# Scan stages of a Mamba-style image model: later state sums, six product slots, image parked in DRAM

### Which function is being tuned?

```python
delta = softplus(dts @ w_dt + b_dt)             # per channel and pixel
def step(h, inp):                               # 4096 pixels, one after the other
    u_i, d_i, b_i, c_i = inp
    dA = jnp.exp(d_i[..., None] * A)
    h = h * dA + (d_i * u_i)[..., None] * b_i[:, None, :]
    y = jnp.einsum('gdn,gn->gd', h, c_i)        # sum over the 16 states
    return (h, y)
# the four directions are added, plus u * D; then norm, gate silu(z), output projection, residual
# layer 0: one delta, B and C for all four directions; layer 1: each direction has its own
```

### Which lines change?

- `H` moves into `xT`, the place of the image, and has 4 slots; `G` takes the space of the old `H` and `G` and has 6. The image is read from DRAM again after each scan stage (in 8 loads, one semaphore each); in layer 1 it is first written to DRAM, beside the front stage.
- `ysum` for pair n is placed one to two pairs later in TensorE's program than before; `keep_y` and the steps of the preparation are moved to other pairs, and the preparation is spread over two steps.
- The x projection and dt are done on two 64-column (64-row) halves of TensorE, 256 pixels each.
- In layer 0 the state is saved by ScalarE (an activation) in place of VectorE (a reduction). GpSimd makes 6 of 16 diagonals in place of 5 in layer 1.

```diff
-NA, NHS, NGS, NCS = 6, 3, 3, 4
+NA, NHS, NGS, NCS = 6, 4, 6, 4
+LAG = (1, 1, 1, 2, 2, 1, 1, 1, 1, 1, 2, 1, 2, 1, 2, 1)
...
-        H = whole("H").rearrange("p (n t) -> p n t", t=T)
-        G = whole("G").rearrange("p (n t) -> p n t", t=T)
+        H = xT[:, :].rearrange("p (n t) -> p n t", t=T)
+        G = arena[:, starts["H"]:starts["H"] + 2 * NGS * T].rearrange("p (n t) -> p n t", t=T)
...
-            return n % 2 == 1 if p == 0 else ly == 1 and n in (0, 7, 9, 11, 13)
+            return n % 2 == 1 if p == 0 else ly == 1 and n in (0, 1, 9, 13, 14, 15)
...
-                    m = e.matmul(dst, w["wx"][:, st.kw, h, :], src, start=(h == 0), stop=(h == 1))
+                    for r in range(2):
+                        dst = ps[CR * r:CR * r + XR, M0, 0:T // 2]
...
+                        m = e.matmul(dst, w["wx"][:, st.kw, h, :], half, start=(h == 0), stop=(h == 1))
...
-                    e.matmul(by_block(ps[:, M0 + h, :]), w["wdt"][32:XR, st.kw, h * P:h * P + P], cr[32:XR, :],
-                             start=True, stop=True).then_inc(dt_done, 1)
+                    for r in range(2):
+                        m = e.matmul(ps[:, M0 + r, T // 2 * h:T // 2 * h + T // 2], w["wdt"][CR * r + 32:CR * r + XR, st.kw, h * P:h * P + P],
+                                     cr[CR * r + 32:CR * r + XR, :], start=True, stop=True)
...
-                        if nx and n == 9:
+                        if late and n == 1:
+                            s.turn_b(late)
...
+                        if nx and n == 10:
                             s.turn_du(nx, nx.p + 1)
-                        if prep and n == 11:
+                        if prep and n == 12:
                             s.xproj(ly, prep, st.it + 2)
-                        if prep and n == 12:
-                            s.turn_b(prep)
+                        if prep and n == 14:
                             s.dt(ly, prep)
-                        if n >= 2:
-                            s.ysum(ly, st, n - 2)
-                        elif st.it:
-                            s.ysum(ly, its[st.it - 1], n + NS - 2)
...
+                        to = st.it * NS + n - 1 - LAG[n]
+                        while summed < to:
+                            s.ysum(ly, its[summed // NS], summed % NS)
+                            summed += 1
...
+                e.activation(carry[:, st.k, 2 * n:2 * n + 2], H[:, x:x + 2, T - 1], ACT.Copy).then_inc(carried, 1)
...
-                        if nx and n == 9:
+                        if late and n == 0:
+                            s.abs_relu(ly, late, 1)
+                        if late and n == 1:
+                            s.exp(late)
+                        if late and n == 2:
+                            s.copy_b(late)
+                            s.log(late)
+                        if late and n == 3:
+                            s.square(late, st.it + 1)
+                        if nx and n == 11:
                             s.copy_du(nx)
-                        if prep and n == 11:
+                        if prep and n == 13:
                             s.copy_rows(prep)
-                        if prep and n == 12:
-                            s.copy_b(prep)
-                        if prep and n == 13:
-                            s.abs_relu(ly, prep)
-                        if prep and n == 14:
-                            s.exp(prep)
                         if prep and n == 15:
-                            s.log(prep)
-                            s.square(prep, st.it + 2)
+                            s.abs_relu(ly, prep, 0)
...
...
-                    if prep:
-                        s.small(prep)
                     for n in range(NS):
                         s.weigh(st, n)
-                        if nx and n == 3:
+                        if prep and n == 3:
+                            s.small(prep)
+                        if nx and n == 6:
                             s.inputs(ly, nx)
...
+                    source = (t["xT"], res)[ly][ds(b, 1)].rearrange("a p l -> (a p) l")
+                    if ly == 1:
+                        e.dma_start(source, xT[:]).then_inc(x_kept, 16)
+                        e.wait_ge(x_kept, b * 16 + 16)
+                        settled(e)
                     barrier(e, b * (NSTG + 2) + (1 + 3 * ly))
                     Sync(e).run(ly)
                     barrier(e, b * (NSTG + 2) + (2 + 3 * ly))
+                    for c in range(NCH):
+                        e.dma_start(xT[:, c * T:c * T + T], source[:, c * T:c * T + T]).then_inc(x_back[c], 16)
```

More of the change, by code:

```diff
@@ L123, in program @@
         gn = sb("gn", [P, 8])
-        xn = G[:, 0:2, :]
+        xn = region("G", 2 * T).rearrange("p (n t) -> p n t", t=T)
         diag = region("a", 9 * P).rearrange("p (a t) -> p a t", a=9)
@@ L166, in program @@
         s_store = sem("result_stored", False)
+        x_kept = sem("image_kept_in_dram", False)
+        x_back = [sem(f"image_back{c}", False) for c in range(NCH)]
         scan_sems = []
@@ L315, in xproj @@
                 for h in range(2):
-                    src, dst = order(ly, kx, cx, h), ps[0:XR, M0, :]
-                    if len(src.shape) == 4:
-                        dst = dst.rearrange("p (a b c) -> p a b c", a=2, b=16)
-                    m = e.matmul(dst, w["wx"][:, st.kw, h, :], src, start=(h == 0), stop=(h == 1))
+                    src = order(ly, kx, cx, h)
+                    for r in range(2):
+                        dst = ps[CR * r:CR * r + XR, M0, 0:T // 2]
+                        if len(src.shape) == 4:
+                            half, dst = src[:, r], dst.rearrange("p (b c) -> p b c", b=16)
+                        else:
+                            half = src[:, T // 2 * r:T // 2 * r + T // 2]
+                        m = e.matmul(dst, w["wx"][:, st.kw, h, :], half, start=(h == 0), stop=(h == 1))
                 m.then_inc(xp_done, 1)
@@ L323, in turn_b @@
                 e = s.e
-                e.wait_ge(cr_done, st.p + 1)
+                e.wait_ge(ar_done, 2 * st.p + 2)
                 for j in range(4):
-                    m = e.matmul(ps[:, M0 + 1, NS * j:NS * j + NS], cr[0:32, j * P:j * P + P], ident[0:32, NS:2 * NS],
-                                 start=True, stop=True)
+                    for r in range(2):
+                        m = e.matmul(ps[HP * r:HP * r + HP, M0, NS * j:NS * j + NS], cr[CR * r:CR * r + 32, j * HP:j * HP + HP],
+                                     ident[CR * r:CR * r + 32, CR * r + NS:CR * r + 2 * NS], start=True, stop=True)
                 m.then_inc(bt_ps, 1)
@@ L331, in dt @@
                 e, w = s.e, lay[ly]
+                e.wait_ge(cr_done, st.p + 1)
                 for h in range(2):
-                    if h == 1:
-                        e.wait_ge(bt_done, st.p + 1)
-                    e.matmul(by_block(ps[:, M0 + h, :]), w["wdt"][32:XR, st.kw, h * P:h * P + P], cr[32:XR, :],
-                             start=True, stop=True).then_inc(dt_done, 1)
+                    for r in range(2):
+                        m = e.matmul(ps[:, M0 + r, T // 2 * h:T // 2 * h + T // 2], w["wdt"][CR * r + 32:CR * r + XR, st.kw, h * P:h * P + P],
+                                     cr[CR * r + 32:CR * r + XR, :], start=True, stop=True)
+                m.then_inc(dt_done, 1)
             def turn_du(s, st, prepped):
@@ L369, in inputs, with skipped @@
                 m.then_inc(b_ready, 1)
-            def skipped(s, ly, st):
+            def skipped(s, st):
                 e, k, c = s.e, st.k, st.c
-                if ly == 1 and k < 2:
+                if k < 2:
                     for h in range(2):
@@ L397, in run @@
                 s.xproj(ly, its[0], 0)
+                s.dt(ly, its[0])
                 s.turn_b(its[0])
-                s.dt(ly, its[0])
                 s.turn_du(its[0], 1)
@@ L413, in run @@
                             s.inputs(ly, nx, 0)
-                        if nx and n == 9:
+                        if late and n == 1:
+                            s.turn_b(late)
+                        if ly == 1 and n == 7:
+                            s.skipped(st)
+                        if nx and n == 10:
                             s.turn_du(nx, nx.p + 1)
-                        if prep and n == 11:
+                        if prep and n == 12:
                             s.xproj(ly, prep, st.it + 2)
-                        if prep and n == 12:
-                            s.turn_b(prep)
+                        if prep and n == 14:
                             s.dt(ly, prep)
-                        if n >= 2:
-                            s.ysum(ly, st, n - 2)
-                        elif st.it:
-                            s.ysum(ly, its[st.it - 1], n + NS - 2)
-                s.ysum(ly, its[-1], NS - 2)
-                s.ysum(ly, its[-1], NS - 1)
+                        to = st.it * NS + n - 1 - LAG[n]
+                        while summed < to:
```

(72 more changed lines are left out.)

36 lines of the change are left out of this document (17 added, 19 removed).

### What did one profiled run look like?

The page is one execution under the profiler, slowest core; times in us unless marked ns, Lnnn a source line. Parts: engine busy times, 40 slices in busy tenths (PEclk is TensorE's granted clock), DMA queues, the critical chain, the costliest instruction groups (busy, mean ns, idle before and its releaser), DMA issues. The chain is left out here.

```text
span 20130.4 us, 708368 instructions
## 1 busy us (share of the span) xinstructions
PE 16154.8 (80%) x314884; PEld 8223.1 (41%) x314884; DVE 12469.6 (62%) x15168; ACT 14277.2 (71%) x22263; POOL 11187.4 (56%) x5731
## 2 busy tenths in 40 slices
PE   8888888667888888766888888766788888866666
PEld 4554443223554444223454444322455444422232
DVE  8997886104997888201898788510599788810132
ACT  5666776996665777898666677799666577789732
POOL 6995895002995889000898689400499589800000
PEclk9999999888999999888999999888899999988877
DMA  1111221000111222000111122100111122200023
GB/s 52 58 57 42 62 69 39 0 0 27 60 58 40 63 66 67 2 0 9 54 59 48 54 62 67 29 0 0 38 58 58 39 65 67 57 0 0 22 88 113
DMA packets 491538, 881.29 MB, mean 44 GB/s; under 512 B 106272, under 2 KB 107944, under 8 KB 485040
## 3 DMA queue, kind: packets, MB, share of 16 engines
q1 hardware_dynamic: 488624, 837.99, 13.8%
HBM read 639.47 MB, written 30.41 MB: 33 GB/s over the span
## 5 line engine op out<-in xcount | busy, mean ns | idle before, releaser
L680 POOL TENSOR_TENSOR arena<-arena 128x1024 f32<-128x1024 f32 x4096 | 9578.2, 2370 | 816.9 <-DVE arena L578 364.6
L578 DVE TENSOR_TENSOR_SCAN arena<-arena,ps 128x512 f32<-128x512 f32 x7168 | 8730.4, 1265 | 1067.8 <-issue 431.6
L501 ACT ACTIVATE arena<-arena,na 128x512 f32<-128x512 f32 x8192 | 5673.8, 719 | 2356.2 <-DVE arena L578 2304.0
L367 PEld LDWEIGHTS ps<-arena 64*64 64x64 f32 x262144 | 4509.4, 142 | 4075.1 <-DVE arena L578 2121.3
L391 PE MATMUL ps<-arena,pair 128*64 128x512 f32 x16384 | 4916.5, 664 | 1054.8 <-DVE ypad L607 632.5
L367 PE MATMUL ps<-arena 64*64 64x64 f32 x262144 | 5081.3, 229 | 363.7 <-DVE arena L578 285.4
L1201 ACT ACTIVATE arena<-V,row_bias 128x2048 f32<-128x2048 f32 (+3 forms) x3072 | 4535.6, 1564 | 135.1 <-PE ps L1136 124.6
L1136 PE MATMUL ps<-arena,w2pick 128*32 128x512 f32 x18432 | 2578.0, 702 | 1501.9 <-ACT arena L1210 937.7
L1256 POOL TENSOR_TENSOR arena<-arena,before 128x512 f32<-128x512 f32 x128 | 148.3, 1159 | 5436.2 <-ACT arena L1210 5436.2
L1235 DVE COPY arena<-ps 128x512 f32<-128x512 f32 x576 | 384.3, 688 | 4075.9 <-PE ps L1153 4075.4
L1136 PEld LDWEIGHTS ps<-arena,w2pick 128*32 128x32 f32 x18432 | 602.6, 124 | 3213.6 <-issue 2145.3
(11 more groups left out here) (210 smaller groups left out, 10751.1 us busy)
## 6 DMA issues: line engine op xcount, KB each, us to landing
arena<-c_rows_dram SPq DMA_DIRECT2D x4096, 128.0 KB
arena<-arena SPq DMA_DIRECT2D x640, 256.0 KB
arena<-in_u_dram SPq DMA_DIRECT2D x64, 1024.0 KB, 7.4
xT<-residual_dram SPq DMA_DIRECT2D x12, 2048.0 KB, 7.8
residual_dram<-xT SPq DMA_DIRECT2D x8, 2048.0 KB, 6.3
xT<-in_xT_dram SPq DMA_DIRECT2D x4, 2048.0 KB, 8.2
out_dram<-xT SPq DMA_DIRECT2D x4, 2048.0 KB, 6.3
c_rows_dram<-arena SPq DMA_DIRECT2D x320, 16.0 KB, 1.5
```

The lines of the kernel that those rows point to most:

```text
L367: m = e.matmul(b[HP * x:HP * x + HP, u, at:at + HP], duT[HP * r:HP * r + HP, it % 2, j, g * HP:g * HP + HP], D[HP * r:HP * r + HP, 2 * q + ...
L501: e.activation(decay[:, j % NA, :], turned(d) if st.turn_b else d, ACT.Exp, scale=w["na"][:, st.kw, g, q:q + 1]).then_inc(a_ready, 1)
L578: e.tensor_tensor_scan(H[:, 2 * (i % NHS) + h, :], decay[:, j % NA, :], b_pair(i)[:, h, :], first, ALU.mult, ALU.add).then_inc(scan_done, 1)
L680: e.tensor_tensor(G[:, 2 * (i % NGS):2 * (i % NGS) + 2, :], H[:, 2 * (i % NHS):2 * (i % NHS) + 2, :], c.to_broadcast([P, 2, T]), ALU.mult) ...
```

### What were the times without the change?

| what | before |
|---|---|
| median of 3 runs | 20120.46 us (20108.46 to 20125.17) |
| profiled execution: time / span | 20132.21 us / 20130.4 us |
| busy share of the span: PE, PEld, DVE, ACT, POOL | 80%, 41%, 62%, 71%, 56% |
| scan stages of the first image | about 139 to 1450 us (layer 0), 1760 to 3360 us (layer 1) |
| last scan of the fourth image | at about 17563 us |
| load of a 2048 KB image, `xT<-in_xT_dram` | 8.2 us from issue to landing, median |
| one B diagonal on GpSimd (L668) / on ScalarE (L450, 4 activations) | 630 ns / 4 x 339 ns |
| the reduction that saves the state (L592) | 129 ns |

### What was predicted before the run?

It took GpSimd's work as the floor and idle time as the gain: per image 50 us in layer 0 plus 90 in layer 1, less 10 for reloads, net 130, so 520 for four images: 19600 us, range 19350 to 19880.

### Did it help?

The edit saved 4.3% of the run time.

The changed kernel took 19250.33 us (median of three, 19241.62 to 19251.24) against 20120.46 us: 870 us less, ratio 0.9567, 95% interval 0.9546 to 0.9589. The profiled execution has a span of 19248.6 us.

What follows compares the result with a forecast made beforehand.

Steps and rivals of the forecast that it cites:

- its frame: Scan stages: no engine's work can shrink much; the change can take idle time, 71 us VectorE (layer 0), 171 us GpSimd (layer 1).
- The step that failed: Layer 0 scan stage: most VectorE idle time, 37.6 of 43.9 us in 800, ends with a ScalarE decay tile behind the preparation.
- The four stops in layer 1: Layer 1: VectorE stops once per step for some 8 us, waiting for inputs, decays or something unnamed; GpSimd runs dry too.
- later state sums: TensorE's one-pair-later sums: named only in the risk that denser work makes TensorE the limit; no gain of their own.
- 50 us an image in layer 0: Layer 0: 35 us of reduction leaving VectorE plus part of 71 us idle, with GpSimd's 1207 us as floor.
- 4% idle in layer 1: Layer 1: GpSimd's floor 1429 us including 32 diagonals; with 4% idle it takes 1490 us, so 90 us less.
- The windows that it used: Profiled scan-stage stretches of 1288 us (layer 0) and 1580 us (layer 1), from which busy and idle times were taken.
- The slots: 4 and 6 slots let GpSimd work through VectorE's stops; six G slots end its state-sum waits, 10.2 us in 800.
- Spreading the preparation: Preparation over two steps, among the means against VectorE's stops for decays and inputs; no separate size given.
- The state's save: Layer 0: the state's reduction leaves VectorE, some 0.07 us a pair, 35 us over 512 pairs per image.
- The reload: Reloading the image holds the back stage by part of 8.2 us, twice; put at 10 us an image.
- The risk of a TensorE-bound kernel: TensorE, busy 1145 of 1288 us, becomes the limit; 256 steps lose 1 us each, about 20420 us; slower: 0.05.

### Why was the prediction right in its sign and wrong in its size?

The forecast was 19600 us (19350 to 19880), 520 us less than before; the measurement is 870 us less, 19250 us. Its direction holds, and so does its frame, that no engine's work shrinks and idle time is what the change takes. It misread which wait made the idle time, and so put what would be left of it far too high.

- **The main cause** is that VectorE stops far less often for TensorE's input tiles, and that GpSimd behind it no longer runs dry. In the kernel before, 1164 of the 1300 us in which VectorE stood before scans (stops over 0.3 us) ended within 0.2 us of the end of a set of input matmuls on TensorE; 204 us of such stops are left. GpSimd's work in the scan stages is fixed (1294 us of 1388 in layer 0, 1446 of 1631 in layer 1). It idled 94 + 185 us for the first image before and 11 + 16 us after. That is 252 us, less 15 us that GpSimd is busier in layer 1, less about 3 us for each of the two reloads: the 231 us that the changed kernel is ahead where the first image's next layer begins. Over four images it is 870, or 218 an image.
- **The step that failed** is the reading of the waits, and with it the idle time that would be left. The forecast put VectorE's stops in layer 0 (37.6 of 43.9 us in 800) down to ScalarE's decay tiles, late behind the preparation. 20.3 of these 37.6 us lie 4 to 7 us after VectorE has begun to take the last step's sum out of PSUM (`keep_y`), in 14 of the 19 steps, with or without preparation beside them; in three of them (at 715.74, 758.28 and 848.78 us) the decay was ready 0.7 to 0.9 us before the scan and the inputs of TensorE 0.12 or 0.13 us. The four stops in layer 1 that it called waits for "inputs, decays or something unnamed" all end 0.13 us after inputs. So the later state sums, which let TensorE make the inputs in time, had no term in the gain. The forecast took 50 us an image in layer 0 and left GpSimd 4% idle in layer 1, without a reason for the 4%, for 90 us; measured for the first image were 83 and 154 us, with 1% idle left. These two terms are 97 us short. The windows that it used (1288 and 1580 us) also left off 100 and 51 us of the stages.
- **The later state sums**, which the forecast had only as a risk, bring about half. With them and the place of `keep_y` alone put back, the changed kernel took 19706 us (455 us more); added to the kernel before with more slots, they brought 402 us. Before, TensorE stood up to 3.6 us before the first sums of a step, 632.5 us in all, with the inputs of the next pairs behind in its program, and resumed at half clock. Early sums also wait for GpSimd's products, 635.8 us with the rest of the change in place against 248.8 us when they come later. How the gain divides between the two waits and the clock wasn't measured.
- **The slots**, which in the forecast let GpSimd work on through a stop, were not the cause. With more slots alone the kernel before took 20150 us, not measurably other than before. They are a condition: the changed kernel with three product and three state slots took 20420 us, slower than before, and GpSimd waited 841 us for state sums, which hold a product slot longer when they come later. With six product slots and three state slots it took 19353 us.
- **Spreading the preparation** was rightly named. Put back into one step it costs 443 us (19694 us). ScalarE's decays come 3.2 to 4.5 us apart in that stretch where VectorE takes a pair in 2.4 us; TensorE stands 278 us in all behind ScalarE, and its granted clock in layer 1 is 0.92 where it is 0.97. These three weren't separated. ScalarE's own wait for the du transposes isn't among the causes: with 477 us of it alone the changed kernel took 19254 us.
- **The state's save** was put at 35 us an image; back on VectorE it cost 87 to 105 us, 22 to 26 us an image. The term was somewhat too high.
- **The reload** was put at 10 us an image and cost about 6.
- **The risk of a TensorE-bound kernel** was looked for on the wrong side. TensorE's inputs were what VectorE already waited for before, and the later sums eased it: the granted clock in the scan stages rose to 0.97, from 0.94 in layer 0 and 0.92 in layer 1.

The halved x projection and dt, and the sixth diagonal on GpSimd, had no run of their own, so their share isn't shown. That the clock no longer falls where these halved matmuls stand (1.00 throughout one such stretch of layer 1, where it was at 0.50 for over 2 us before) speaks for a share, which may sit inside the 402, 443 and 455 us, as each of them was measured with other parts present. The single effects don't add up exactly: 20150 us with the slots, 19748 with later sums as well, and from there to 19250 are 498 us, where spread and save, each taken back alone, cost 443 and 87 to 105.

### What carries over to other kernels?

When several engines are each some 90% busy and the work of the busiest can't shrink, take its idle time as the possible gain, over the whole stage, and ask for each in-order program what stands behind every wait. A consumer that may be late (here the state sums) belongs behind the producers that others wait for, and it needs enough buffers to be late; more buffers without the new order bring nothing, the new order without the buffers is a loss. Extra work on the engines that feed the pace-setter has to be spread so that in no stretch their regular output comes slower than it is taken. And before a stop is put down to the engine that the profile names, compare with it the end times of all that the stopped instruction needs: here the name was ScalarE where TensorE's tile had come last, 0.12 us before the stop ended.

### What was not expected of the hardware?

- TensorE's granted clock was found at 0.50 after pauses as short as 2.31 us, and also where it had not paused: from 2552 to 2554 us in the kernel before, with TensorE busy for 2.00 of every 2 us since 2534. When the work behind a pause turned slow differs: after 2.31 us the first 64 matmuls still took 1.16 us and a later 64 took 1.99 us; after 2.88 us the first 64 took 1.86 us, and after 3.53 us the first sums took 1.98 us. Of the 4096 sets of 64 input matmuls, 470 took over 1.5 us in the kernel before and 285 in the changed one.
- GpSimd's multiplication, 2370 ns on average before, averages 2458 ns when it is never idle, yet its busy time for all 4096 rose by only 1% (9578.2 to 9670.7 us, 2361 ns each). The longer duration is mostly overlap of one instruction with the next.
- A wait of 477 us in all on ScalarE, 256 times, left the time within 4 us of the changed kernel, while bunched preparation, with waits on ScalarE and TensorE, cost 443 us.
